# A two-layer conditioned transformer on one core: the first layer's turned maxima take a scores bank, and three steps of TensorE's order change places

## Chip, core and metric

The kernel runs on one core of a Trainium2 chip. The metric is the device time of one execution in microseconds (us), as a median of several executions. Times inside the execution are counted from the start of its span.

## What is computed

Sixteen sequences of 128 tokens with 128 features pass two layers. The first, to which the change belongs, is a transformer block with 16 heads of 8 features; the second has 16 heads of 64 and, in place of one feed-forward block, eight experts that each pick 256 of the 2048 tokens. Cut to the first layer:

```
h = layernorm(x) * (1 + scale1) + shift1          # scale, shift, gate from cond
Q, K, V = h @ Wq + bq, h @ Wk + bk, h @ Wv + bv   # 16 heads of 8
attn = softmax(Q K^T / sqrt(8));  o = attn V
x = x + gate1 * (o @ Wo + bo)
x = x + gate2 * (gelu(layernorm(x)*(1+scale2)+shift2 @ W1 + b1) @ W2 + b2)
```

All of it is kept, the exact softmax with its row maxima too.

## The kernel before

Each engine has its own instruction stream, written out by hand, and the streams meet only in semaphores: `wait_ge(S["name"], n)` holds an engine until the n-th event of that name. An engine runs its stream in order. The first layer's attention is a software pipeline over sequences, a function `step0(b, ...)` on every engine. Step b handles four sequences at once at different depths. In the names below n = b+1, f = b+2, t = b-1, u = b-2.

What one sequence goes through, by the names in the code:

- Front (f): `turn_x0` transposes the normalised rows, VectorE's `hidden0` scales and shifts them (hT), `project_k0`, `project_q0`, `project_v0` project. VectorE copies kb and kT, ScalarE copies qT, GpSimd masks Km and Qm by head.
- Rough scores (n): `scores0(n, 0)` and `scores0(n, 1)` compute bf16 scores, queries in the partitions, two PSUM banks each (banks 0 to 3). VectorE's `maxima0` reduces them to negated row maxima (mnP). `turn_max0` transposes these by a matmul against identb; the output lies in PSUM bank 4. ScalarE's `copy_max0` brings them to mnT.
- Exact scores (b): `scoresT0` computes float32 scores with the keys in the partitions into the banks 0 to 3 (four matmuls on a quarter of the rows each, two passes per matmul, so 8 records), `add_max0` adds the maxima from mnT by 16 small bf16 matmuls on quarters of the rows. ScalarE's four `exps` write EX. `values0(b, g)`, g = 0 to 3, multiplies by the values into bank 4, a 1 in a further column giving the sums. ScalarE's `copy_values` takes bank 4 to oTs.
- Back: `values_back(t)` transposes oTs into bank 7, VectorE's `scale_o0` divides (o0), `turn_o0` transposes o0, ScalarE's `bias_o0` adds the bias (o0T), `project_o0` multiplies by Wo, VectorE's `gate_o0` (aT) scales, `turn_a0` transposes, VectorE's `add_o0` adds to X.

TensorE's order in a step before is: scoresT0(b), add_max0(b), project_o0(u), project_v0(n), turn_x0(f), turn_a0(u), values0(b,0), scores0(n,0), values0(b,1), values0(b,2), scores0(n,1), values_back(t), values0(b,3), project_k0(f), turn_max0(n), project_q0(f), turn_o0(t). Because the turned maxima share bank 4 with the values, `turn_max0` waits for `copy_values(b)` (semaphore a_oT) besides the maxima. ScalarE's order is exps 0 to 3, copy_v0, copy_values, copy_max0, copy_qT, bias_o0(t). VectorE's order, which stays, is copy_kT, gate_o0(u), hidden0(f), add_o0(u), maxima0 twice, scale_o0(t), copy_kb(f), norm0, stats0.

Steps 2 to 13 run in a hardware loop on TensorE (`Fori`), the others are unrolled. After step 14 TensorE issues `front_ff(0)` (four transposes for the feed-forward block, which VectorE's `shift_ff(0)` waits for) and then step 15; VectorE threads feed-forward work between its steps from step 12 on. All `transposed` calls are recorded at line L311.

Of the kernel before, what the change touches and what calls it, by code (L numbers as in the profile page):

```python
# [8 lines left out]
B, N, D = 16, 128, 128  # L9
# [38 lines left out]
def cond_seq_kernel(nc, x, const, param, w_ada, wqkv0, wo, w1, w2, w_ada1, wqkv1, wout,  # L48
# [6 lines left out]
    ALU, ACT, AX = mybir.AluOpType, mybir.ActivationFunctionType, mybir.AxisListType  # L55

    ctx = ExitStack()
    with ctx:
# [10 lines left out]
        identb = sb("identb", [128, 128], bf16)  # L69
# [37 lines left out]
        mnP = sb("mnP", [128, 128], bf16)  # L107
        mnT = sb("mnT", [128, 128], bf16)
# [105 lines left out]
        PS = ctx.enter_context(nc.psum_tensor("PS", [128, 8, 512], f32))  # L214
# [31 lines left out]
        S = {n: sem(n) for n in names if n != "e_gx"}  # L246
# [4 lines left out]
        def later(i):  # L251

            return not isinstance(i, int) or i > 0
# [43 lines left out]
        def _(pe):  # L297
# [17 lines left out]

            def turn_max0(n):
                pe.wait_ge(S["a_m"], n * 2 + 2)
                if later(n):
                    pe.wait_ge(S["a_oT"], n * 1)
                nc.tensor.matmul(PS[:, 4, 0:128], mnP[:, :], identb[:, :], start=True, stop=True)\  # L320
                    .then_inc(S["a_mT"], 1)

            def add_max0(b):
                pe.wait_ge(S["a_mTs"], b * 1 + 1)
                for i in range(GH):
                    for g in range(NG):
                        mm = nc.tensor.matmul(PS[:, g, 128 * i:128 * i + 128], selb[quarter(g), i, :],  # L327
                                              mnT[quarter(g), :], start=False, stop=(i == GH - 1),
                                              skip_group_check=True)
                        if i == GH - 1:  # L330
                            mm.then_inc(S["a_sT"], 1)

            def scoresT0(b):
                pe.wait_ge(S["a_kT"], b * 1 + 1)
                pe.wait_ge(S["a_qm"], b * 1 + 1)
                for g in range(NG):
                    nc.tensor.matmul(bank(g), kT[quarter(g), :], Qm[quarter(g), :, :], start=True, stop=False,  # L337
                                     skip_group_check=True)

            def values0(b, g):  # L340
                pe.wait_ge(S["a_e"], b * NG + g + 1)
                if g == 0:
                    pe.wait_ge(S["a_v"], b * 1 + 1)
                    if later(b):
                        pe.wait_ge(S["a_oT"], b * 1)
                for h in range(GH):
                    mm = nc.tensor.matmul(PS[32 * h:32 * h + 32, 4, 128 * g:128 * g + 128],  # L347
                                          Vp[:, GH * g + h, :], EX[:, GH * g + h, :], start=True, stop=True,
                                          tile_position=(0, 32 * h))
                mm.then_inc(S["a_pv"], 1)  # L350
# [20 lines left out]
            def turn_o0(t):  # L371
                pe.wait_ge(S["a_o"], t * 1 + 1)
                transposed(PS[:, 7, 0:128], o0[:, :, :].rearrange("p h d -> p (h d)")).then_inc(S["a_oo"], 1)

            def project_o0(t):
                pe.wait_ge(S["a_o2"], t * 1 + 1)
                nc.tensor.matmul(PS[:, 7, 128:256], Wo[:, :], o0T[:, :], start=True, stop=True)\
                    .then_inc(S["a_wo"], 1)
# [22 lines left out]
            def project_v0(n):  # L401
                pe.wait_ge(S["a_qT"], n * 1 + 1)
                nc.tensor.matmul(PS[:, 5, 256:384], hT[:, :], Wqkv0[:, 256:384], start=True, stop=True)\
                    .then_inc(S["a_vp"], 1)

            def step0(b, attn, scored, front, tail, tail2):


                n, f, t, u = b + 1, b + 2, b - 1, b - 2
                if attn:  # L410
                    scoresT0(b)
                    add_max0(b)
                if tail2:
                    project_o0(u)
                if scored:
                    project_v0(n)
                if front:
                    turn_x0(f)
                if tail2:
                    turn_a0(u)  # L420
                if attn:
                    values0(b, 0)
                if scored:
                    scores0(n, 0)
                if attn:
                    values0(b, 1)
                    values0(b, 2)
                if scored:
                    scores0(n, 1)
                if tail:  # L430
                    values_back(t)
                if attn:
                    values0(b, 3)
                if front:
                    project_k0(f)
                if scored:
                    turn_max0(n)
                if front:
                    project_q0(f)
                if tail:  # L440
                    turn_o0(t)

            step0(-2, False, False, True, False, False)
            step0(-1, False, True, True, False, False)
# [41 lines left out]
            front_ff(0)  # L486
            step0(B - 1, True, False, False, True, True)
            pe.wait_ge(ld_w2, 64)
            project_o0(B - 2)
            hidden_ff(0, 0)  # L490
            turn_a0(B - 2)
# [322 lines left out]
        def _(act):  # L814
            act.wait_ge(ld_c, 64)
            nc.scalar.activation(sT[:, :], p("cT"), ACT.Exp, scale=-1.0).then_inc(pre_e, 1)

            def step0(b, attn, scored, front, tail):
                n, f, t = b + 1, b + 2, b - 1

                def exps(g):
                    act.wait_ge(S["a_sT"], b * NG + g + 1)
                    if later(b):
                        act.wait_ge(S["a_pv"], b * NG + g - NG + 1)
                    nc.scalar.activation(EX[:, GH * g:GH * g + GH, :].rearrange("p h n -> p (h n)"),  # L825
                                         bank(g), ACT.Exp, scale=float(1.0 / np.sqrt(np.float32(HD0))))\
                        .then_inc(S["a_e"], 1)

                def copy_qT():
                    act.wait_ge(S["a_qk"], f * 2 + 2)  # L830
                    if later(f):
                        act.wait_ge(S["a_qm"], f * 1)
                        act.wait_ge(S["a_s"], f * 2)
                    nc.scalar.activation(qT[:, :], PS[:, 5, 0:128], ACT.Identity, bias=p("bq"))\
                        .then_inc(S["a_qT"], 1)

                def copy_values():
                    act.wait_ge(S["a_pv"], b * NG + NG)
                    if later(b):
                        act.wait_ge(S["a_ot"], b * 1)  # L840
                    nc.scalar.activation(oTs[:, :], bank(4), ACT.Copy).then_inc(S["a_oT"], 1)

                def bias_o0():
                    act.wait_ge(S["a_oo"], t * 1 + 1)
                    if later(t):
                        act.wait_ge(S["a_wo"], t * 1)
                    nc.scalar.activation(o0T[:, :], PS[:, 7, 0:128], ACT.Identity, bias=p("bv"))\
                        .then_inc(S["a_o2"], 1)

                def copy_max0():  # L850
                    act.wait_ge(S["a_mT"], n * 1 + 1)
                    nc.scalar.activation(mnT[:, :], PS[:, 4, 0:128], ACT.Copy).then_inc(S["a_mTs"], 1)

                def copy_v0():
                    act.wait_ge(S["a_vp"], n * 1 + 1)
                    if later(n):
                        act.wait_ge(S["a_pv"], n * NG)
                    else:
                        act.wait_ge(pre_vpad, 1)
                    nc.scalar.activation(Vp[:, :, 0:HD0], PS[:, 5, 256:384].rearrange("p (h d) -> p h d", d=HD0),  # L860
                                         ACT.Copy).then_inc(S["a_v"], 1)

                if attn:
                    exps(0)
                    exps(1)
                    exps(2)
                    exps(3)
                if scored:
                    copy_v0()
                if attn:  # L870
                    copy_values()
                if scored:
                    copy_max0()
                if front:
                    copy_qT()
                if tail:
                    bias_o0()

            step0(-2, False, False, True, False)
            step0(-1, False, True, True, False)  # L880
            step0(0, True, True, True, False)
            with act.Fori(1, B - 2) as b:
                step0(b, True, True, True, True)
            step0(B - 2, True, True, False, True)
            step0(B - 1, True, False, False, True)

            def gelu(n, c):
                act.wait_ge(S["b_f1"], FC0 * n + c + 1)
# [95 lines left out]
                    .then_inc(pre_wr, 1)  # L984

            gelu(0, 0)
            step0(B, False, False, False, True)
            gelu(0, 1)
            act.wait_ge(ld_w1, 16)
            upper_weights(0)  # L990
# [846 lines left out]
```

## Time and profile before

| | |
|---|---|
| median of 3 runs | 583.9 us (583.25 to 586.3) |
| profiled execution | 583.93 us, its span 581.9 us |
| TensorE (PE) busy | 485.7 us, 83% of the span |
| VectorE (DVE) busy | 365.0 us, 63% |
| ScalarE (ACT) busy | 288.5 us, 50% |
| GpSimd (POOL) busy | 234.8 us, 40% |
| first layer's attention | from 12 us to about 137 us of the span |

The span runs from the first to the last instruction of the profiled execution; 2.0 us of the execution's time lie outside it. PE is TensorE's matmul side, PEld its weight load, which can run beside a matmul. A matmul's end is modelled, so two successive ones can overlap in the records.

### The profile page before, as it was taken

To read this page: it belongs to the slowest core of one execution; us is meant where nothing else is said; L and a number is where in the kernel's file an instruction comes from. 1 tells how busy PE (TensorE), PEld (TensorE's weight loads), DVE (VectorE), ACT (ScalarE), POOL (GpSimd) and SP (SyncE) were. 2 spreads that over 40 slices of the span, in tenths; PEclk is the share of its full clock that TensorE was granted. 3 is DMA by queue.
4 is the path that set the end of the run, shared out by engine and by line. 5 is a ranking of instruction groups with operands and counts; after the bars stand their busy time and mean duration, and the time that the engine had idled before them with its cause. 6 is when DMAs were issued, how large, how long until landed. Compare 5 with 4: busy or idle time off the path is not lost.

```text
span 581.9 us, 12964 instructions
## 1 busy us (share of the span) xinstructions
PE 485.7 (83%) x4245; PEld 365.3 (63%) x4245; DVE 365.0 (63%) x1002; ACT 288.5 (50%) x572; POOL 234.8 (40%) x280
## 2 busy tenths in 40 slices
PE   3788888977989899999999999999999964458770
PEld 2445554533445688888878888888888753436660
DVE  3687777876775576667766677666775447672220
ACT  1355555544346466766667666676666530004220
POOL 1443333432165334553345533455334010036854
PEclk9999999997998799999999999999999995579885
DMA  8500000000120000000000000000000013002322
GB/s 287 227 1 0 0 0 0 0 2 1 41 105 0 2 1 2 2 0 0 0 0 0 0 0 0 0 0 0 0 0 1 1 54 96 0 20 38 43 33 18
DMA packets 10920, 14.17 MB, mean 24 GB/s; under 512 B 913, under 2 KB 9489, under 8 KB 10513
## 3 DMA queue, kind: packets, MB, share of 16 engines
q1 hardware_dynamic: 8080, 11.71, 5.7%
q0 software_dynamic: 2816, 2.16, 2.9%
q8 instruction: 13, 0.21, 0.2%
q14 instruction: 11, 0.08, 0.0%
HBM read 10.66 MB, written 3.21 MB: 24 GB/s over the span
## 4 chain that ended last, share of the span: by engine, by line
PE 62%; issue 12%; DVE 11%; ACT 7%; POOL 3%; DMA 3%; SPq 0%; ACTq 0%; DVEq 0%; POOLq 0%
PE PS L311 11%; PE PS L561 7%; PE PS L532 5%; PE PS L643 4%; PE PS L571 3%; PE PS L347 3%; ACT qr L898 3%; PE PS L337 3%; PE PS L575 3%; PE PS L572 3%; PE PS L474 3%; PE PS L795 2%; PE PS L744 2%; PE PS L467 2%; POOL out L1764 2%
## 5 line engine op out<-in xcount | busy, mean ns | idle before, releaser
L1646 POOL TENSOR_TENSOR rq<-sse,mhalf 128x8 f32<-128x8 f32 x64 | 104.8, 1637 | 7.9 <-POOL sse L1642 5.7
L1257 DVE TENSOR_REDUCE ss<-sq 128x8 f32<-128x512 f32 x64 | 43.6, 682 | 49.9 <-ACT sq L901 49.8
L1642 POOL TENSOR_TENSOR sse<-ss,epsT 128x8 f32<-128x8 f32 x64 | 18.8, 294 | 131.5 <-DVE ss L1257 131.4
L561 PE MATMUL PS<-Va,EX 128*128 128x65 f32 x512 | 66.1, 278 | 3.2 <-issue 1.9
L561 PEld LDWEIGHTS PS<-Va,EX 128*128 128x128 f32 x512 | 63.5, 195 | 6.9 <-issue 3.4
L929 ACT ACTIVATE EX<-PS 128x512 f32<-128x512 f32 x64 | 36.5, 597 | 46.2 <-PE PS L537 45.8
L898 ACT ACTIVATE qr<-PS 128x512 f32<-128x512 f32 x64 | 38.9, 608 | 33.5 <-PE PS L575 33.5
L1026 ACT ACTIVATE gB<-PS,P 128x256 f32<-128x256 f32 x32 | 13.4, 470 | 70.3 <-PE PS L783 70.1
L1272 DVE TENSOR_REDUCE mnP<-PS 128x4 bf16<-128x512 f32 x64 | 42.4, 686 | 4.9 <-PE PS L618 2.2
L311 PE MATMUL PS<-K,qn 128*128 128x128 f32 x256 | 40.0, 279 | 5.8 <-ACT sq L901 4.0
L1265 DVE TENSOR_TENSOR qn<-qr,rq 128x512 f32<-128x512 f32 x64 | 42.3, 682 | 0.0
L825 ACT ACTIVATE EX<-PS 128x512 f32<-128x512 f32 x64 | 33.0, 603 | 16.6 <-PE PS L327 16.6
L1081 DVE TENSOR_REDUCE mnP<-PS 128x8 bf16<-128x1024 f32 x32 | 37.7, 1219 | 4.6 <-PE PS L359 4.4
L901 ACT ACTIVATE sq<-PS 128x512 f32<-128x512 f32 x64 | 39.3, 614 | 0.0
L1657 POOL TENSOR_TENSOR Km<-kb,K 128x512 bf16<-128x512 bf16 x16 | 17.0, 1063 | 53.6 <-DVE kb L1072 53.6
L532 PE MATMUL PS<-QT,KT 64*128 64x128 f32 x512 | 37.7, 287 | 0.0
L311 PEld LDWEIGHTS PS<-K,qn 128*128 128x128 f32 x256 | 27.9, 144 | 13.0 <-issue 7.4
L532 PEld LDWEIGHTS PS<-QT,KT 64*128 64x128 f32 x512 | 31.6, 190 | 5.0 <-issue 3.2
L1358 DVE RECIPROCAL rec<-PS 128x4 f32<-128x4 f32 x64 | 11.5, 180 | 36.5 <-PE PS L561 36.0
L571 PE MATMUL PS<-WqkvR,h 128*128 128x512 f32 x64 | 32.7, 511 | 2.0 <-DVE h L1245 2.0
L1752 POOL DMA_INDIRECT GX<-rows,idx x16 | 15.8, 988 | 44.0 <-DVE idx L1602 39.5
L643 PEld LDWEIGHTS PS<-Wout,o1T 128*128 128x128 f32 x256 | 30.9, 192 | 2.1 <-ACT o1T L937 0.9
(213 smaller groups left out, 1094.5 us busy)
## 6 DMA issues: line engine op xcount, KB each, us to landing
FC<-in_fc SPq DMA_DIRECT2D x2, 2048.0 KB, 10.9
FC<-in_wqkv SPq DMA_DIRECT2D x1, 1536.0 KB, 7.9
rows<-R SPq DMA_DIRECT2D x1, 1088.0 KB, 5.4
out<-X SPq DMA_DIRECT2D x1, 1024.0 KB, 5.1
X<-in_x SPq DMA_DIRECT2D x1, 896.0 KB, 7.4
W<-in_w SPq DMA_DIRECT2D x2, 256.0 KB, 7.9
Wout<-in_wout SPq DMA_DIRECT2D x1, 512.0 KB, 8.9
B2S<-in_b2s SPq DMA_DIRECT2D x1, 512.0 KB, 9.7
```

Of the source, the lines that this page charges most:

```text
L311: return nc.tensor.transpose(o, i, ident)
L532: nc.tensor.matmul(PS[:, g % 2, 128 * i:128 * i + 128], KT[rows64(h), h // 2, :], QT[rows64(h), h // 2, :], start=(i == 0), stop=False, sk ...
L561: mm = nc.tensor.matmul(PS[:, 5 + g % 2, w * i:w * i + w], EX[:, GH * g + i, :], Va[:, head1(g, i), :], start=True, stop=True)
L571: nc.tensor.matmul(o, h[:, 0, :], WqkvR[:, w], start=True, stop=False)
L643: mm = nc.tensor.matmul(PS[:, at, 0:128], o1T[:, i, :], Wout[:, i, :], start=(i == 0), stop=(i == HP - 1))
L898: nc.scalar.activation(qr[:, j, :], bank(4 - j % 2), ACT.Copy).then_inc(S["c_qr"], 1)
L901: nc.scalar.activation(sq[:, j % 2, :], bank(4 - j % 2), ACT.Square, scale=1.0 / float(np.sqrt(np.float32(HD1)))).then_inc(S["c_sq"], 1)
L1081: V.tensor_reduce(mnP[:, :].rearrange("p (g r) -> p g r", r=32)[:, 2 * q:2 * q + 2, 0:GH], PS[:, 2 * q:2 * q + 2, :].rearrange("p g (h k) ...
L1257: V.tensor_reduce(ss[:, j, :], sq[:, j % 2, :].rearrange("p (h d) -> p h d", d=HD1), AX.X, ALU.add)\
L1265: V.tensor_tensor(qn[:, j, :].rearrange("p (h d) -> p h d", d=HD1), qr[:, j, :].rearrange("p (h d) -> p h d", d=HD1), rq[:, j, :].unsqueez ...
L1272: V.tensor_reduce(mnP[:, 32 * g:32 * g + GH], bank(SB[g % 2]).rearrange("p (h k) -> p h k", h=GH), AX.X, ALU.max, negate=True).then_inc(S[ ...
L1646: Q.tensor_tensor(o, ve, mhalf[:, 0:w], ALU.pow).then_inc(s_out, 1)
```

## The change

`turn_max0` writes to PSUM bank 0 in place of bank 4 and loses its wait for a_oT. Since the next exact scores overwrite bank 0, the wait for mnT (a_mTs) moves from `add_max0` ahead of `scoresT0`, and ScalarE's `copy_max0` comes ahead of `copy_values`. `turn_o0(u)` leaves the end of the step before and stands between `scoresT0` and `add_max0`; ScalarE's `bias_o0(u)` accordingly stands ahead of the exps. `project_o0(u)` goes behind `project_v0(n)`. `scores0(n,0)` goes ahead of `values0(b,0)`. ScalarE's loop begins one step later.

```diff
             def turn_max0(n):
                 pe.wait_ge(S["a_m"], n * 2 + 2)
-                if later(n):
-                    pe.wait_ge(S["a_oT"], n * 1)
-                nc.tensor.matmul(PS[:, 4, 0:128], mnP[:, :], identb[:, :], start=True, stop=True)\
+                nc.tensor.matmul(PS[:, 0, 0:128], mnP[:, :], identb[:, :], start=True, stop=True)\
                     .then_inc(S["a_mT"], 1)
 
             def add_max0(b):
-                pe.wait_ge(S["a_mTs"], b * 1 + 1)
                 for i in range(GH):
...
             def scoresT0(b):
+                pe.wait_ge(S["a_mTs"], b * 1 + 1)
                 pe.wait_ge(S["a_kT"], b * 1 + 1)
                 pe.wait_ge(S["a_qm"], b * 1 + 1)
...
                 if attn:
                     scoresT0(b)
+                if tail2:
+                    turn_o0(u)
+                if attn:
                     add_max0(b)
+                if scored:
+                    project_v0(n)
                 if tail2:
                     project_o0(u)
-                if scored:
-                    project_v0(n)
                 if front:
                     turn_x0(f)
                 if tail2:
                     turn_a0(u)
-                if attn:
-                    values0(b, 0)
                 if scored:
                     scores0(n, 0)
                 if attn:
+                    values0(b, 0)
                     values0(b, 1)
                     values0(b, 2)
...
                     turn_max0(n)
                 if front:
                     project_q0(f)
-                if tail:
-                    turn_o0(t)
...
             step0(B - 1, True, False, False, True, True)
             pe.wait_ge(ld_w2, 64)
+            turn_o0(B - 2)
             project_o0(B - 2)
...
-            def step0(b, attn, scored, front, tail):
-                n, f, t = b + 1, b + 2, b - 1
+            def step0(b, attn, scored, front, tail2):
+                n, f, u = b + 1, b + 2, b - 2
...
                 def bias_o0():
-                    act.wait_ge(S["a_oo"], t * 1 + 1)
-                    if later(t):
-                        act.wait_ge(S["a_wo"], t * 1)
+                    act.wait_ge(S["a_oo"], u * 1 + 1)
+                    if later(u):
+                        act.wait_ge(S["a_wo"], u * 1)
...
                 def copy_max0():
                     act.wait_ge(S["a_mT"], n * 1 + 1)
-                    nc.scalar.activation(mnT[:, :], PS[:, 4, 0:128], ACT.Copy).then_inc(S["a_mTs"], 1)
+                    nc.scalar.activation(mnT[:, :], PS[:, 0, 0:128], ACT.Copy).then_inc(S["a_mTs"], 1)
...
+                if tail2:
+                    bias_o0()
                 if attn:
                     exps(0)
                     exps(1)
...
                     exps(3)
                 if scored:
                     copy_v0()
+                    copy_max0()
                 if attn:
                     copy_values()
-                if scored:
-                    copy_max0()
                 if front:
                     copy_qT()
-                if tail:
-                    bias_o0()
...
             step0(0, True, True, True, False)
-            with act.Fori(1, B - 2) as b:
+            step0(1, True, True, True, False)
+            with act.Fori(2, B - 2) as b:
                 step0(b, True, True, True, True)
             step0(B - 2, True, True, False, True)
             step0(B - 1, True, False, False, True)
+            step0(B, False, False, False, True)
...
             gelu(0, 0)
-            step0(B, False, False, False, True)
+            step0(B + 1, False, False, False, True)
             gelu(0, 1)
```

## Rows read from the trace of the kernel before

**Rows 1.** Busy time by stretch: bounds and length, each engine's busy us, granted clock, DMA.

```profile
40.40:109.40 69.00, 61.20 (x760) 35.23 (x761) 51.90 (x131) 37.27 (x91) 27.95 (x41) 1.00 0.00 0
...
130.00:138.00 8.00, 6.26 (x18) 2.97 (x15) 4.99 (x17) 2.87 (x4) 3.56 (x5) 0.50 0.00 1
172.00:180.00 8.00, 6.45 (x12) 3.70 (x13) 5.08 (x16) 2.17 (x4) 4.71 (x5) 0.57 0.00 0
```

**Rows 2.** The chain that ended last: start, us, what; steps 0, 3, 8 and 12.

```profile
26.50 0.05 issue
...
40.39 1.14 PE PS L337 x8
...
80.45 0.60 ACT oTs L841
...
102.60 1.14 PE PS L337 x8
```

**Rows 3.** Timeline of one step (8): start, us, engine, line, operands, count, idle before.

```profile
74.96 1.14 PE L337 MATMUL PS<-Qm,kT 32*128 32x512 f32 x8
75.89 0.43 PE L327 MATMUL PS<-mnT,selb 32*128 32x128 bf16 x16
76.25 0.49 PE L377 MATMUL PS<-o0T,Wo 128*128 128x128 f32 x2
76.40 2.06 ACT L825 ACTIVATE EX<-PS 128x512 f32<-128x512 f32 x4 [0.96 <-PE PS L327]
76.58 0.39 PE L403 MATMUL PS<-Wqkv,hT 128*128 128x128 f32 x2
76.90 0.41 DVE L1097 TENSOR_SCALAR aT<-PS,P,adaT 128x128 f32<-128x128 f32 x1
77.37 0.33 PE L311 MATMUL PS<-K,aT 128*128 128x128 f32 x1
77.62 0.43 PE L347 MATMUL PS<-EX,Vp 128*32 128x128 f32 x8
77.86 0.29 DVE L1103 TENSOR_TENSOR X<-PS,X 128x128 f32 x1
77.98 0.39 PE L359 MATMUL PS<-Km,qT 32*128 32x512 bf16 x2
78.41 2.36 DVE L1081 TENSOR_REDUCE mnP<-PS 128x8 bf16<-128x1024 f32 x2 [0.26 <-PE PS L359]
78.88 0.39 PE L359 MATMUL PS<-Km,qT 32*128 32x512 bf16 x2
80.14 0.49 PE L392 MATMUL PS<-hT,Wqkv 128*128 128x128 f32 x2
81.19 0.22 PE L320 MATMUL PS<-identb,mnP 128*128 128x128 bf16 x1 [0.56 <-ACT oTs L841]
81.44 0.28 ACT L852 ACTIVATE mnT<-PS 128x128 bf16<-128x128 f32 x1 [0.40 <-PE PS L320]
81.87 0.71 PE L337 MATMUL PS<-Qm,kT 32*128 32x512 f32 x4
```

**Rows 4.** Timeline of the first steps: the turned maxima of step 0, turn_o0 ahead of step 2.

```profile
26.55 0.23 PE L320 MATMUL PS<-identb,mnP 128*128 128x128 bf16 x1 [0.78 <-DVE mnP L1081]
...
26.99 1.14 PE L337 MATMUL PS<-Qm,kT 32*128 32x512 f32 x8
...
33.22 0.27 PE L311 MATMUL PS<-K,o 128*128 128x128 f32 x1
...
33.42 1.14 PE L337 MATMUL PS<-Qm,kT 32*128 32x512 f32 x8
```

**Rows 5.** Timeline of steps 14 and 15: shift_ff(0), gate_o0(13), turn_a0(13).

```profile
123.08 1.36 DVE L1203 TENSOR_SCALAR hB<-PS,adaT 128x128 f32<-128x128 f32 x4 [0.86 <-PE PS L311]
...
126.89 0.38 DVE L1097 TENSOR_SCALAR aT<-PS,P,adaT 128x128 f32<-128x128 f32 x1
...
127.33 0.33 PE L311 MATMUL PS<-K,aT 128*128 128x128 f32 x1 [2.57 <-DVE aT L1097]
```

## The prediction

> **What bounds the kernel now.** I read the views in this order: the busy time by stretch, the chain that ended last, then the timeline of single steps of the first layer. By stretch, TensorE is busy for 61.20 of 69.00 us in the steady steps, at the full granted clock (1.00, so 2.4 GHz), and VectorE for 51.90 [rows 1]. Neither is full: an order of waits sets the step. The chain of waits gives the step's length: scoresT0 of step 3 starts at 40.39 and that of step 12 at 102.60, so nine steps take 62.21 us, 6.91 us each, without scatter [rows 2]. Within a step the chain runs along TensorE's stream to values0(b,3), over ScalarE's copy of the values (80.45, 0.60 us) and back to turn_max0 [rows 2]. That copy ends at 81.05. The maxima which turn_max0 turns had ended at 78.41 + 2.36 = 80.77, and turn_max0 starts at 81.19 [rows 3]. In step 0, where there is no wait for the copy, turn_max0 follows the maxima's end by 0.05 us [rows 2, 4]. So the wait on the shared bank costs 81.19 - (80.77 + 0.05) = 0.37 us per step.
>
> The reader should also see that this wait is one link of a loop: rough scores, maxima, turned maxima, exact scores, added maxima, then the back of sequence u, and only then the next rough scores. What counts is the length of the whole loop after the change, not the one link.
>
> **The step before, on one scale.** I count from the start s of scoresT0 (L337, 74.96) [rows 3]: add_max0 (L327) s+0.93, project_o0 (L377) s+1.29, project_v0 (L403) s+1.62, gate_o0 (aT) on VectorE s+1.94, turn_a0 s+2.41, values0(0) s+2.66, add_o0 on VectorE s+2.90 to 3.19, scores0(0) s+3.02, maxima (L1081) s+3.45 to 5.81, turn_max0 (L320) s+6.23, next scoresT0 s+6.91.
>
> **Part by part.**
>
> *The lost wait:* -0.37 us, if TensorE is free then (checked below).
>
> *The wait for mnT ahead of scoresT0.* From turn_max0 to the copy's start are 81.44 - 81.19 = 0.25 us, the copy lasts 0.28, and TensorE starts 0.14 us after a copy of ScalarE that it waits for (81.19 against 81.05): 0.67 us [rows 2, 3]. Before, from turn_max0 to scoresT0 were 81.87 - 81.19 = 0.68 us, filled by project_q0, turn_o0 and the loop's return [rows 3]. So 0.00 in the loop. But where nothing was long in between, it costs: in step 0 the two stood 26.99 - 26.55 = 0.44 us apart, so +0.2 us there [rows 4]. Queued behind this wait are the add_max0 matmuls, and behind them exps, kT and Qm: the whole step. The earlier copy_max0 delays copy_values and copy_qT by about 0.9 us; values_back and project_v0 need them only in the next step, over 1.5 us later, so nothing.
>
> *turn_o0 between scoresT0 and add_max0.* No row shows a full 128-row transpose between matmuls on quarters. Below, one transpose followed by another kind of work holds TensorE for 33.42 - 33.22 = 0.20 us [rows 4], and turn_a0 for 77.62 - 77.37 = 0.25 us [rows 3]; A gain is excluded, since TensorE gets one piece of work more ahead of add_max0; 0.15 is my lower end, if a quarter of it falls where scoresT0's last quarters drain (its records run to s+1.14 while add_max0 starts at s+0.93, an overlap of 0.21 us). Above, a full-height matmul may have to wait until all quarters are through, so those 0.21 us come on top: 0.25 + 0.21 = 0.46. I take 0.28, near the two rows, which are the same kind of instruction ahead of another kind, and a little for the drain. It is paid ahead of everything else: +0.28 us per step. Its former place, ahead of the next scoresT0, gives nothing back, as that time is now the wait for mnT.
>
> Here a rule speaks against the change. By the Trainium skill ("TensorE: Matmul & The Clock Gate", section on packing small matmuls) a weight load overlaps matmuls in flight only when its row group differs. By that rule a full-height turn_o0 would keep its load and its neighbour's exposed. The trace agrees only in part: project_o0, of full height, starts at 76.25 while add_max0's records run to 76.32 [rows 3].
>
> *bias_o0 behind it.* turn_o0 starts near s+0.95; ScalarE takes it up 0.3 us later, needs some 0.36 us for the 128x128 copy with bias (mnT's copy of the same size takes 0.28 without one [rows 3]) and TensorE could start project_o0 at about s+1.75 to s+1.88. The exps can start at s+1.7 at the earliest anyway (before s+1.44 [rows 3], plus 0.28). So it costs nothing by 0.02 to 0.1 us; if turn_o0 slips further, both slip with it.
>
> *project_v0 ahead of project_o0.* It holds TensorE as long as project_o0, which has the same two passes of 128 columns: 76.58 - 76.25 = 0.33 us [rows 3]. gate_o0, turn_a0 and all behind wait for project_o0: +0.33 us.
>
> *scores0(0) ahead of values0(0).* values0(0) took 77.98 - 77.62 = 0.36 us in between [rows 3]. But VectorE now binds: gate_o0, hidden0 and add_o0 stand ahead of the maxima, and add_o0 ends 3.19 - 1.94 = 1.25 us after gate_o0's start. Before, the maxima started 3.45 - 1.94 = 1.51 us after it. So -0.26 us, not -0.36. exps(1) does not bind: half of 2.06 us behind s+1.72 is s+2.8, rough scores start at s+3.27.
>
> Sum for a steady step: -0.37 + 0.00 + 0.28 + 0.33 - 0.26 = -0.02 us. As a schedule: add_max0 s+1.21, project_v0 s+1.57, project_o0 s+1.90, gate_o0 s+2.55, turn_a0 s+3.02, scores0(0) s+3.27, add_o0 to s+3.80, maxima s+3.80 to 6.16, turn_max0 s+6.21, next scoresT0 s+6.88: 0.03 less than before.
>
> *Is TensorE free in time?* Before, project_k0 starts 80.14 - 78.88 = 1.26 us after scores0(1), and scores0(1) 0.90 us after scores0(0). Now values0(0) is in that stretch too: 0.90 + 0.36 = 1.26, so scores0(1) at s+4.53 (the second maxima need it at s+4.95 - 0.43 = s+4.52) and project_k0 at s+5.79. Its two passes take 0.3, so turn_max0 could start at s+6.1. The cover is 0.1 us; a step in which it is gone loses just that.
>
> **The ends.** All other steps differ from the steady one. Step 0: +0.2 as above. Step 1 has no back part: the lost wait -0.37, the wait for mnT +0.15 (unrolled, no loop return), order -0.05: -0.3. Steps 2 to 11: 10 x -0.03 = -0.3. Steps 12 to 14, partly unrolled, lie near zero for the same reasons; I put +0.1 for all three. After step 14 the chain goes over front_ff(0) to shift_ff(0) at 123.08, which VectorE had been waiting for by 0.86 us, and from there along VectorE to gate_o0(13) at 126.89, for which TensorE waits 2.57 us [rows 5]. front_ff(0) comes earlier by the lost wait and by turn_o0, which no longer stands ahead of it: -0.37 - 0.20 = -0.6 us, and turn_o0(13) hides in the 2.57 us. Behind that the order is the same as before. Total: +0.2 - 0.3 - 0.3 + 0.1 - 0.6 = -0.9 us. Nothing later waits for a clock of its own but TensorE's, so it passes to the end.
>
> The profiled execution took 583.93 us (span 581.9), which is the median of the runs, 583.9. So 583.0 us.
>
> **Rivals.**
>
> *The clock falls elsewhere.* After the idle 2.57 us at 127.33 [rows 5], TensorE runs at 0.50 (1.2 GHz) from 130 to 138, and again at a mean of 0.57 from 172 to 180 [rows 1]. With turn_o0 in step 15 and VectorE's work earlier, the idle time falls to about 2.0 us. If the clock then stays up, half of the 6.26 busy us would go at most, of which some lies beside VectorE's 4.99: about 2.4 us. With the forecast's -0.9 that is 580.6 us. For it: the idle gap does shrink. Against: 130 to 138 keeps its other gaps. The same may go wrong the other way. Together with a cheap turn_o0 (0.15 in place of 0.28, 13 x -0.13 = -1.7) it is the faster side. Chance 0.19.
>
> *turn_o0 stands exposed between the quarters.* If its load and add_max0's cannot run beside matmuls, it costs some 0.28 + 0.27 = 0.55 us (one transpose's length of 0.27 more [rows 4]), and bias_o0 and with it exps and project_o0 slip too: 13 x 0.27 = +3.5, so 586.5 us. Its price decides: above 0.28 + 0.9/13 = 0.35 us per step the kernel is slower than before, above 0.28 + 3.8/13 = 0.57 by more than 0.5%. Against it: project_o0 behind add_max0 [rows 3]. It is what the Trainium skill's rule above would make of the step. Chance 0.13.
>
> *Nothing moves at all:* the maxima no longer wait on the bank but on TensorE, whose stream to project_k0 got longer by the 0.28 and the 0.33. Then a step stays at 6.91 or gains back only the end's 0.6: 583.3 us. Chance 0.18; that leaves 0.50 for the forecast.
>
> **How the numbers follow.** The forecast's own range is 583.0 with turn_o0 between 0.15 and 0.46 in 13 steps (2 to 14), so -1.7 and +2.3: 581.3 to 585.3. To hold 8 in 10 it must take in half of each outer rival: 580.6 to 586.1. What can be told from no change is 0.5%, 2.9 us, so below 581.0 or above 586.8. Of the clock rival 0.15 and of the forecast 0.03 lie below: faster 0.18. Of the exposed turn_o0 0.07 and of the clock rival, where the low stretch grows, 0.03 lie above: slower 0.10. Same 0.72.
>
> **What the profile after would show.** The gap from the maxima's end to turn_max0 falls from 0.42 to 0.05 us (the lost wait is real). scoresT0 starts 0.67 us behind turn_max0, released by mnT. add_max0 starts 1.15 to 1.3 us after scoresT0, not 0.93 (the price of turn_o0; over 1.4 the second rival is true). gate_o0 starts near s+2.55; the maxima follow add_o0 on VectorE and no longer scores0. scoresT0 recurs every 6.88 us. gate_o0(13) follows the last maxima 0.6 us sooner. I am wrong if the step falls to 6.7 or rises to 7.1, or if the low clock's stretch behind 128 us is gone or doubled.

## The result: a small gain, of the steady steps and of TensorE's clock

| | before | after |
|---|---|---|
| median of the 7 runs each | 583.9 us | 582.67 us |
| profiled execution (span) | 583.93 us (581.9) | 583.27 us (581.3) |
| ratio after to before | | 0.995, 95% interval 0.9928 to 0.9972 |
| the same two kernels in a second session (median of 17 and of 12 runs) | 583.97 us | 580.86 us, ratio 0.9954, interval 0.9927 to 0.9982 |
| steady step of the first layer | 6.91 us | 6.76 us |

By the medians the gain is 1.2 us where 0.9 was forecast, by the means of the same seven runs 2.0 us. By the recorded ratio it is 2.9 us (1.6 to 4.2), and the second session's ratio agrees (2.7 us; its medians differ by 3.1). So it is more than the forecast's sum, and it lies right at the 0.5% that was named as the border. Single executions of one kernel differ by as much as that, in part for a reason that the profile shows at the layer's start.

First the stretches, which answer to [rows 1]: busy us per engine, then the granted clock.

```profile
40.40:109.40 69.00, 64.33 (x776) 35.85 (x774) 52.55 (x134) 37.44 (x93) 28.04 (x40) 1.00 0.00 0
130.00:138.00 8.00, 6.85 (x22) 3.13 (x22) 4.89 (x18) 2.93 (x4) 3.35 (x5) 0.50 0.00 1
172.00:180.00 8.00, 6.32 (x16) 3.73 (x16) 5.44 (x17) 2.63 (x5) 4.97 (x6) 0.79 0.00 0
```

TensorE is busy for 64.33 of 69 us now, 61.20 before: less of the step is waiting. The low clock from 130 to 138 us is still there. From 172 to 180 us the mean granted clock is 0.79 in place of 0.57; what that is worth stands at this section's end.

The chain that ended last, against [rows 2] (start, us, what):

```profile
35.26 1.14 PE PS L335 x8
42.03 1.14 PE PS L335 x8
...
102.84 1.14 PE PS L335 x8
```

Step 3 starts at 42.03 and step 12 at 102.84: 60.81 us for nine steps, 6.76 each. But step 3 comes 1.64 us later than before's 40.39. What the steady steps win was first lost.

One steady step, against [rows 3]. In it L335 is scoresT0, L324 add_max0, L401 project_v0, L375 project_o0, L357 the rough scores, L345 the values, L318 turn_max0:

```profile
75.22 0.23 PE L318 MATMUL PS<-identb,mnP 128*128 128x128 bf16 x1
...
75.81 0.31 PEld L335 LDWEIGHTS PS<-Qm,kT 32*128 32x128 f32 x8 [0.28 <-ACT mnT L851]
75.81 1.14 PE L335 MATMUL PS<-Qm,kT 32*128 32x512 f32 x8
...
76.88 0.14 PEld L311 LDWEIGHTS PS<-K,o 128*128 128x128 f32 x1 [0.76 <-issue]
76.88 0.33 PE L311 MATMUL PS<-K,o 128*128 128x128 f32 x1
77.14 0.23 PEld L324 LDWEIGHTS PS<-mnT,selb 32*128 32x128 bf16 x16
77.14 0.40 PE L324 MATMUL PS<-mnT,selb 32*128 32x128 bf16 x16
77.33 0.37 ACT L846 ACTIVATE o0T<-PS,P 128x128 f32<-128x128 f32 x1 [0.82 <-PE PS L311]
...
77.47 0.49 PE L401 MATMUL PS<-Wqkv,hT 128*128 128x128 f32 x2
...
77.75 0.30 PEld L375 LDWEIGHTS PS<-o0T,Wo 128*128 128x128 f32 x2
77.80 0.44 PE L375 MATMUL PS<-o0T,Wo 128*128 128x128 f32 x2
...
78.39 0.41 DVE L1097 TENSOR_SCALAR aT<-PS,P,adaT 128x128 f32<-128x128 f32 x1 [0.37 <-PE PS L375]
...
79.13 0.39 PE L357 MATMUL PS<-Km,qT 32*128 32x512 bf16 x2
79.36 0.29 DVE L1103 TENSOR_TENSOR X<-PS,X 128x128 f32 x1 [0.20 <-PE PS L311]
...
79.44 0.86 PE L345 MATMUL PS<-EX,Vp 128*32 128x128 f32 x24
79.57 2.35 DVE L1081 TENSOR_REDUCE mnP<-PS 128x8 bf16<-128x1024 f32 x2
...
80.24 0.39 PE L357 MATMUL PS<-Km,qT 32*128 32x512 bf16 x2
```

The reader should see five things. turn_max0 no longer waits for a copy. The exact scores wait for mnT, and start 0.59 us after turn_max0. turn_o0 starts 1.07 us after them, and add_max0 1.33 us (0.93 before). The maxima follow add_o0 on VectorE. All 24 matmuls of the values 0 to 2 are one row.

The weight loads show what turn_o0 does there. Before, add_max0's loads were these:

```profile
75.47 0.14 PEld L327 LDWEIGHTS PS<-mnT,selb 32*128 32x128 bf16 x4 [0.20 <-issue]
...
75.90 0.25 PEld L327 LDWEIGHTS PS<-mnT,selb 32*128 32x128 bf16 x12 [0.29 <-issue]
```

Four of them were done while the exact scores (74.96 to 76.10) still ran; now turn_o0's load starts only with its matmul at 76.88, and all 16 of add_max0's start at 77.14. By the Trainium skill ("TensorE: Matmul & The Clock Gate", section on packing small matmuls) a load overlaps matmuls in flight only when its row group differs; a full-height load differs from none, and at turn_o0 the trace agrees. Later in the same step it does not: project_o0's load, of full height too, starts at 77.75, while the records of project_v0's matmuls run to 77.96.

Last the start and the end of the layer, against [rows 4] and [rows 5]:

```profile
27.31 0.29 PE L318 MATMUL PS<-identb,mnP 128*128 128x128 bf16 x1
...
28.06 2.09 PE L335 MATMUL PS<-Qm,kT 32*128 32x512 f32 x8
...
122.86 1.36 DVE L1203 TENSOR_SCALAR hB<-PS,adaT 128x128 f32<-128x128 f32 x4 [0.33 <-PE PS L311]
...
126.67 0.38 DVE L1097 TENSOR_SCALAR aT<-PS,P,adaT 128x128 f32<-128x128 f32 x1
...
127.11 0.47 PE L311 MATMUL PS<-K,aT 128*128 128x128 f32 x1 [2.01 <-DVE aT L1097]
```

The exact scores of step 1 take 2.09 us where before's took 1.14: the array still runs at half speed (1.2 GHz) there. The profile's clock column reads 1.00 in this stretch (24 to 31 us), but the durations of one and the same instruction decide. Before, the speed came up during step 0.

turn_a0(13), with its wait of 2.01 us, takes 0.47 us here and took 0.33 before: the clock falls earlier now. The rows behind it show what becomes of the lead. L347 and L345 are values0 of step 15, L1097 is gate_o0(14), L1220 adds a feed-forward result to X in VectorE. Before:

```profile
127.59 0.86 PE L347 MATMUL PS<-EX,Vp 128*32 128x128 f32 x24
...
133.81 0.38 DVE L1097 TENSOR_SCALAR aT<-PS,P,adaT 128x128 f32<-128x128 f32 x1
...
170.77 0.68 DVE L1220 TENSOR_TENSOR X<-PS,X 128x512 f32<-128x512 f32 x1
...
187.60 0.68 DVE L1220 TENSOR_TENSOR X<-PS,X 128x512 f32<-128x512 f32 x1
```

After:

```profile
127.51 1.51 PE L345 MATMUL PS<-EX,Vp 128*32 128x128 f32 x24
...
133.84 0.38 DVE L1097 TENSOR_SCALAR aT<-PS,P,adaT 128x128 f32<-128x128 f32 x1
...
170.90 0.68 DVE L1220 TENSOR_TENSOR X<-PS,X 128x512 f32<-128x512 f32 x1
...
186.56 0.68 DVE L1220 TENSOR_TENSOR X<-PS,X 128x512 f32<-128x512 f32 x1
```

The lead at gate_o0(13) is 0.22 us (126.67 against 126.89). At gate_o0(14) it is gone, at 170.90 the changed kernel is 0.13 us behind, and at 186.56 it is 1.04 us ahead. So the 0.66 us between these two profiled executions do not come from the steps, whose gain was taken back by the slow start and the earlier fall of the clock. They come from TensorE's clock between 171 and 187 us, in a part of the kernel that the change does not touch: that stretch took 16.83 us before and 15.66 after, at a granted clock of 0.80 against 0.89, with VectorE and ScalarE equally busy (10.75 and 10.76 us, 7.54 both). Of the other twelve profiles below, only the one with the bank alone has the long form (16.88); the rest lie from 15.3 to 15.7, the filled kernel before with 15.53 among them. Whether the long form belongs to the kernel before or comes by the execution is not shown, as that kernel was profiled only once.

### The profile page after: what moved, and what is told of

Same layout as the page of the kernel before. It is cut to its first block, busy times and chain, and to the rows that moved or that the text cites. A ratio compares the mean times of both kernels' runs of the same rounds, so it can differ in the third digit from the quotient of the medians.

```text
span 581.3 us, 12953 instructions
## 1 busy us (share of the span) xinstructions
PE 490.9 (84%) x4245; PEld 366.7 (63%) x4245; DVE 364.0 (63%) x1002; ACT 288.2 (50%) x572; POOL 235.1 (40%) x280
## 4 chain that ended last, share of the span: by engine, by line
PE 64%; issue 11%; DVE 9%; ACT 7%; POOL 4%; DMA 3%; SPq 0%; ACTq 0%; DVEq 0%; POOLq 0%
PE PS L311 11%; PE PS L560 7%; PE PS L531 5%; PE PS L642 4%; PE PS L570 3%; PE PS L335 3%; PE PS L345 3%; ACT qr L898 3%; PE PS L574 3%; PE PS L571 3%; PE PS L472 2%; PE PS L465 2%; POOL out L1764 2%; PE PS L743 2%; PE PS L357 2%
```

## Experiments

Each steady step below is the distance of successive scoresT0 rows in the profiled execution; times and ratios are against runs of the kernel before on the same chip. Medians of before differ between sessions (583.6 to 586.0), so only ratios and steps are compared across them.

**Bank alone.** Before, with

```diff
-                if later(n):
-                    pe.wait_ge(S["a_oT"], n * 1)
-                nc.tensor.matmul(PS[:, 4, 0:128], mnP[:, :], ...
+                nc.tensor.matmul(PS[:, 0, 0:128], mnP[:, :], ...
             def add_max0(b):
-                pe.wait_ge(S["a_mTs"], b * 1 + 1)
...
             def scoresT0(b):
+                pe.wait_ge(S["a_mTs"], b * 1 + 1)
...
                     copy_v0()
+                    copy_max0()
                 if attn:
                     copy_values()
-                if scored:
-                    copy_max0()
```

and with copy_max0 reading bank 0.

> The kernel before with the bank alone changed: turned maxima in bank 0, the wait for mnT ahead of the exact scores, copy_max0 ahead of copy_values; turn_o0, project_o0 and the rough scores stay where they were. Theory (the step's chain): turn_max0 follows the maxima by 0.05 us, but turn_o0 at the step's end must now wait for o0, which VectorE finishes 0.49 us after the maxima, so the next exact scores start 0.54 + 0.36 = 0.90 us after the maxima in place of 1.10: a steady step of 6.7 us, 0.2 less than before, 2.5 us in all, about 581 us. Rival (the lost wait gives its whole 0.37 us): a step of 6.54 us, about 579 us. Rival (the time only turns into another wait): a step of 6.91 us, 583.9 us.

Measured: a step of 6.92 us; ratio 1.0006 (0.9986 to 1.0025). The last rival holds, my number does not. The timeline:

```profile
89.91 0.23 PE L318 MATMUL PS<-identb,mnP 128*128 128x128 bf16 x1 [0.20 <-DVE mnP L1078]
...
90.06 0.29 DVE L1088 TENSOR_TENSOR o<-PS,rec 128x128 f32<-128x128 f32 x1
...
90.40 0.33 PE L311 MATMUL PS<-K,o 128*128 128x128 f32 x1
...
90.97 1.14 PE L335 MATMUL PS<-Qm,kT 32*128 32x512 f32 x8 [0.23 <-issue]
```

turn_max0 comes 5.86 us after its scoresT0 (84.05) in place of 6.23, so the 0.37 us are won. Then turn_o0 waits for o0 (done at 90.35), and the loop's return, which ran in the shadow of earlier work before (0.36 us from turn_o0 to the exact scores), stands behind it in the open: 0.57 us. From the maxima's end to the exact scores it is 1.12 us, before it was 1.10: the wait has turned into two others of the same length.

**Order of the rough scores alone.** Before, with

```diff
-                    values0(b, 0)
...
                     scores0(n, 0)
                 if attn:
+                    values0(b, 0)
                     values0(b, 1)
```

> The kernel before with only the rough scores moved: scores0(n,0) ahead of values0(b,0). Theory (the parts act only together): VectorE's maxima end some 0.3 us earlier, but turn_max0 still waits for copy_values, which hangs on values0(b,3), and that does not move, since the same matmuls stand ahead of it in another order: a steady step of 6.9 us, the time of before within 0.2%. Rival (each part gives its own share): 0.26 to 0.33 us less per step, 6.6 us, 3.4 to 4.3 us in all.

Measured: 6.68 us (83.07 to 89.74); ratio 0.9962 (0.9928 to 0.9996). A miss for the theory. The chain of this kernel:

```profile
85.80 0.32 PE PS L359 x2
86.12 0.79 PE PS L347 x24
86.91 0.32 PE PS L359 x2
...
88.42 0.60 ACT oTs L840
89.02 0.14 issue
89.16 0.22 PE PS L320
```

The chain does run over copy_values, as argued. But the same matmuls in another order are not equally long: in the chain of the profile before, the values took 0.35 us for 8 and 0.57 us for 16 with rough scores between them; the 24 in one piece take 0.79. The three lengths lie on one line, 0.13 us for a group and 0.0275 us for each matmul. One group less is 0.13 us, and with the closer start of the next exact scores (0.58 us after turn_max0, 89.16 to 89.74, not 0.68) it makes the 0.23 us.

**Bank and order.** Both edits on before, turn_o0 at the step's end.

> The kernel before with the bank and the rough scores moved, turn_o0, bias_o0 and project_o0 where they were before. Theory: the maxima end 0.3 us earlier, turn_max0 follows by 0.05 us, turn_o0 waits for o0 and the loop's return stands exposed behind it (0.57 us from turn_o0 to the exact scores, as with the bank alone), so the exact scores start 1.1 us after the maxima as before: a step of 6.6 us, 4 us less than before, so even 2 us less than the changed kernel. Rival (turn_o0 has to leave the loop's end for anything to be gained): 6.9 us, the time of before.

Measured: 6.57 us; ratio 0.9935 (0.9896 to 0.9974). The theory holds. Beside order alone the bank is worth 0.11 us now. With the order alone the exact scores start 1.21 us after the maxima's end, over copy_values; with both it is 1.11 us, over o0 and the loop's return. In the kernel before, the way over copy_values took 1.10 us, no longer than that, so there the bank had nothing to give.

**All but the order.** The changed kernel with scores0(n,0) behind values0(b,0) again (the order edit above, reversed).

> The changed kernel with the rough scores put back behind values0(b,0); bank, turn_o0 and project_o0 stay changed. Theory (the order of the rough scores carries the gain, the moved turn_o0 and project_o0 cost more than the bank gives): the maxima start 1.5 us after gate_o0 again in place of 1.18, a steady step of 7.0 to 7.1 us, longer than before's 6.91, 585 to 586.5 us where before takes 584. Rival (the order is worth only TensorE's 0.15 us, as united values matmuls save): 6.9 us, the time of before.

Measured: 7.11 us, 0.20 more than before; ratio 1.0025 (0.9999 to 1.0051). Its maxima start 1.52 us after gate_o0:

```profile
78.35 0.41 DVE L1098 TENSOR_SCALAR aT<-PS,P,adaT 128x128 f32<-128x128 f32 x1 [0.37 <-PE PS L375]
...
79.87 2.36 DVE L1082 TENSOR_REDUCE mnP<-PS 128x8 bf16<-128x1024 f32 x2 [0.26 <-PE PS L357]
```

So the order is worth 0.35 us per step in the changed kernel, and the other three parts together lose 0.20.

**turn_o0 ahead of the exact scores.** The changed kernel with

```diff
-                if attn:
-                    scoresT0(b)
                 if tail2:
                     turn_o0(u)
                 if attn:
+                    scoresT0(b)
                     add_max0(b)
```

> The changed kernel with turn_o0(u) ahead of the exact scores in place of behind them, all else as changed. Theory (turn_o0 costs 0.40 us between the exact scores and the added maxima, because it stands exposed there): add_max0 starts 0.93 us after scoresT0 again in place of 1.33; turn_o0 waits for o0, so scoresT0 starts about 0.74 us after the maxima in place of 0.64; a steady step of 6.45 to 6.5 us in place of 6.76, 3.6 us less in all than the changed kernel: 577.5 to 580 us. Rival (turn_o0 costs the same 0.2 to 0.4 us wherever it stands on this chain): a step of 6.7 to 6.8 us, the changed kernel's time.

Measured: 6.49 us; 579.97 us against 584.33, ratio 0.9925 (0.9901 to 0.9948). The theory holds; its links are met within 0.05 us:

```profile
67.65 0.33 PE L311 MATMUL PS<-K,o 128*128 128x128 f32 x1
...
67.91 1.14 PE L335 MATMUL PS<-Qm,kT 32*128 32x512 f32 x8
...
68.44 0.11 PEld L324 LDWEIGHTS PS<-mnT,selb 32*128 32x128 bf16 x4 [0.22 <-issue]
68.87 0.40 PE L324 MATMUL PS<-mnT,selb 32*128 32x128 bf16 x16
```

add_max0 is back at 0.96 us behind the exact scores, with four of its loads done ahead. Standing first in the loop's body in place of last, turn_o0 has the loop's return ahead of it, where TensorE waits for o0 anyway. It takes 0.26 us to the exact scores, but about half of that lies in the wait for mnT: the scores start 0.79 us after the maxima's end, in the changed kernel 0.65.

**turn_o0 twice.** The changed kernel, the transpose issued a second time into PSUM bank 7, columns 384 to 511.

> The changed kernel with turn_o0's transpose issued twice, the first into an unused quarter of bank 7. Theory (of the 0.40 us that add_max0 starts later, 0.15 is the transpose's own time, the pitch of values_back's four, and 0.25 the emptying and refilling of the array around it): the second costs only 0.15 us per step, 6.90 us. Rival (each transpose costs the whole 0.40): a step of 7.15 us.

Measured: 6.87 us (0.11 more), ratio 0.9979 (0.9952 to 1.0006). Of the 0.40 us, then, 0.11 is the transpose itself and 0.29 comes from its place between two groups of matmuls on quarters: turn_o0 starts 0.14 us later behind the exact scores than add_max0 did, and the remaining 0.15 us lie between it and add_max0.

**project_o0 first, twice tried.** The changed kernel, and the kernel with turn_o0 ahead, each with

```diff
+                if tail2:
+                    project_o0(u)
                 if scored:
                     project_v0(n)
-                if tail2:
-                    project_o0(u)
```

> The changed kernel with project_o0(u) ahead of project_v0(n) again, turn_o0 staying between the exact scores and the added maxima. Theory (there project_v0 only fills the wait for bias_o0, which is ready 0.05 to 0.1 us before): project_o0 starts at most 0.05 us earlier, a steady step of 6.7 to 6.75 us in place of 6.76. Rival (project_v0 costs its 0.33 us there too): 6.43 us.

> The changed kernel with turn_o0(u) ahead of the exact scores and project_o0(u) ahead of project_v0(n) again. Theory (project_v0 stands on the chain to gate_o0, 0.33 us, as o0T is ready early once turn_o0 is): gate_o0 0.3 us earlier than with turn_o0 ahead alone, a steady step of 6.15 to 6.25 us in place of 6.49, 576 to 577 us. Rival (exps 0 and 1 bind next, as the rough scores overwrite their banks; or TensorE is simply full): 6.3 to 6.5 us, 578 to 580 us.

Measured: in the changed kernel 6.76 us, nothing (ratio 0.9943, 0.9915 to 0.997, as the changed kernel's own); with turn_o0 ahead 6.27 us in place of 6.49, 576.87 us against 585.97, ratio 0.9862 (0.9811 to 0.9914). In the changed kernel bias_o0's result comes only then:

```profile
77.48 0.49 PE L375 MATMUL PS<-o0T,Wo 128*128 128x128 f32 x2 [0.20 <-ACT o0T L846]
```

That is 1.94 us after its scoresT0 (75.54), against 1.99 with project_v0 ahead. So project_v0 cost at most 0.05 us there: it filled the wait for bias_o0. The price belongs to turn_o0's place. Where turn_o0 is early, project_v0 is in the way, though for 0.22 us and not for 0.33.

**TensorE's clock at the start.** Four matmuls more ahead of the first turned maxima, in the changed kernel, in the kernel before, and in the changed kernel with turn_o0 ahead and project_o0 first:

```diff
-            def step0(b, attn, scored, front, tail, tail2):
+            def step0(b, attn, scored, front, tail, tail2, fill=0):
...
+                for _ in range(fill):
+                    nc.tensor.matmul(PS[:, 7, :], identb[:, :], selb[:, :, :], start=True, stop=True)
                 if scored:
                     turn_max0(n)
...
-            step0(-1, False, True, True, False, False)
+            step0(-1, False, True, True, False, False, fill=4)
```

> The changed kernel with four more matmuls (128x512, bf16, into the unused bank 7) ahead of the turned maxima of sequence 0, where TensorE waits 1.7 us; their result is never read. Theory (the executions near 583.4 us are those in which TensorE's clock rises only in step 1, those near 581.0 us those in which it rises in step 0): the clock is up in step 0, two-pass projections take 0.49 us and not 0.80 us from there, the exact scores of step 2 start near 33 us and not at 35.3 us, and all executions lie within 580.5 to 581.7 us. Rival (the spread comes from a later stage): scoresT0 of step 2 moves, but the times stay spread over 581 to 584 us.

> The same four matmuls in the kernel before. Theory: the slower executions near 586.2 us vanish and all lie within 582.8 to 584.2 us; the difference to the filled changed kernel is 2.5 us, which is 13 steps of 0.15 us and 0.5 us at the layer's end. Rival: a spread up to 586 us stays, and the difference of the two filled kernels is under 1.2 us.

> The same kernel with the four matmuls of filling ahead of the turned maxima of sequence 0 besides. Theory: the clock is up in step 0, 2 us less than without: 574 to 575 us, and a narrower spread. Rival: the later low stretch of the clock, between 128 and 140 us, grows in exchange, and the gain is under 1 us.

And the changed kernel unaltered:

> The changed kernel once more, unaltered. Theory (in an execution either step 0 or only step 1 brings TensorE's clock up, by chance of its timing, and that is worth 2.6 us): its times fall into a group near 581 us and one near 583.4 us again, the steady step of the profiled execution is 6.76 us, and scoresT0 of step 2 starts near 33 us if the profiled time is near 581 and near 35.3 us if it is near 583.4. Rival (the late clock belongs to the changed kernel): all executions in one group, and scoresT0 of step 2 at 35.3 us whatever the time.

Measured: filled changed kernel 580.42 us (five of six runs within 579.98 to 581.38, one at 577.44), ratio 0.9913 (0.9889 to 0.9937); filled before 582.69, ratio 0.9966 (0.9951 to 0.9981), but still spread over 580.88 to 585.07; filled best kernel 574.89, ratio 0.9844 (0.9797 to 0.9891), by the medians of six runs each 2.0 us less than unfilled. The medians of the two filled kernels differ by 2.3 us, near the expected 2.5. In the filled changed kernel steps 0 and 1 take 12.99 us (19.55 to 32.54); in the first profile of the changed kernel 15.62 (19.64 to 35.26). The unaltered kernel's second profile, of an execution of 580.85 us, fell on the other side:

```profile
20.03 2.09 PE L335 MATMUL PS<-Qm,kT 32*128 32x512 f32 x8
...
22.48 0.51 PE L401 MATMUL PS<-Wqkv,hT 128*128 128x128 f32 x2
27.23 1.14 PE L335 MATMUL PS<-Qm,kT 32*128 32x512 f32 x8
...
33.28 1.14 PE L335 MATMUL PS<-Qm,kT 32*128 32x512 f32 x8
```

Against the profile of 583.27 us, step 2 starts at 33.28 in place of 35.26, turn_a0(13) at 125.11 in place of 127.11, and the executions differ by 2.42 us; the steady step is 6.76 in both. So the 2.0 us of the start pass through to the end, and the late clock does not belong to the changed kernel: it comes and goes with the execution. Of the other ten profiles of unfilled kernels, six show half speed throughout step 0 and into step 1 and four do not, the kernel before among the latter. The two neat groups that I expected are not there: eleven of the second session's runs lie from 578.55 to 583.32 with no gap wider than 1.6 us, and one at 586.77. The clock at the start explains about 2 us of the spread, the clock between 171 and 187 us about 1 us; the rest stays open.

The same profile against that of the kernel before: turn_a0(13) is 2.22 us earlier (127.33 there), the X of 168.90 us 1.87 us earlier (170.77 there), and the execution is 3.08 us shorter. So where both executions had the clock early, the layer's gain is 2.2 us, of which 1.9 are left at 170 us, and about 1 us more comes from the clock behind that.

The profiled steps in one place:

| kernel | steady step, us | ratio to before |
|---|---|---|
| before | 6.91 | 1 |
| bank alone | 6.92 | 1.0006 |
| order alone | 6.68 | 0.9962 |
| bank and order | 6.57 | 0.9935 |
| all but the order | 7.11 | 1.0025 |
| changed | 6.76 | 0.995 |
| changed, project_o0 first | 6.76 | 0.9943 |
| changed, turn_o0 twice | 6.87 | 0.9979 |
| changed, turn_o0 ahead | 6.49 | 0.9925 |
| the same, project_o0 first | 6.27 | 0.9862 |
| the same, filled | 6.27 | 0.9844 |

The kernel in the last line but one beats before and after: 13 steps of 0.64 us are 8.3 us; the medians differ by 9.1.

## Why the prediction was right, and where its sum was off

*What the change comes to.* The forecast was a small gain that is mostly eaten on the way, 583.0 us; the median is 582.67. The likeliest case was the right one, but that the number fits so closely is in part luck: the profiled execution won 0.12 us per step more than forecast, lost 2.1 us at the start to the clock, and won 1.2 us back from it behind 171 us. The steady step was put at -0.03 us and is -0.15; the terms of the sum:

| term | forecast | measured |
|---|---|---|
| lost wait on bank 4 | -0.37 | -0.37 (bank alone, scoresT0 to turn_max0 5.86 against 6.23) |
| turn_max0 to scoresT0 | 0.00 | -0.09 (0.59 against 0.68) |
| add_max0 later, behind turn_o0 | +0.28 | +0.40 |
| add_max0 to project_o0 | +0.33 | +0.30 |
| project_o0 to gate_o0 | 0 | -0.06 |
| gate_o0 to the maxima | -0.26 | -0.33 |
| sum | -0.02 | -0.15 |

*The mis-sized terms.* turn_o0's price is the largest, 0.40 and not 0.28, within the bounds given (0.15 to 0.46); 0.29 of it comes from its place. It also lies above the 0.35 us from which, by the forecast's own sum, the kernel would have been slower than before. That it is faster all the same is due to three smaller errors the other way: 0.09 us from turn_max0 to scoresT0, 0.06 from project_o0 to gate_o0 and 0.07 from gate_o0 to the maxima. The wait for mnT was taken at 0.14 us from ScalarE's end to TensorE's start, from a row in which the copy's release went to turn_max0; for the exact scores the chain shows 0.04. And VectorE reaches the maxima 1.18 us after gate_o0's start, not 1.25.

*TensorE free in time.* I had turn_max0 possible 0.1 us before the maxima are done, with project_k0 2.52 us behind the first rough scores. The matmuls of the values in one piece shorten this to 2.37, so the cover held (turn_max0 starts 0.06 us after the maxima's end at 75.16). It was thin: the chain after runs over project_k0, so TensorE's stream and the maxima are ready at almost the same time.

*bias_o0.* "Nothing, by 0.02 to 0.1 us" was right: 0.05 (project_o0 first, in the changed kernel).

*project_v0.* The 0.33 us stand in the sum, but their cause was named wrongly: not project_v0 in the way, but bias_o0's result behind the late turn_o0. Put project_v0 behind project_o0 and the step stays at 6.76 us.

*The ends.* After step 14 shift_ff(0) starts 0.83 us after the maxima's end (122.03), before 1.34: -0.51, forecast -0.6. TensorE's idle time ahead of turn_a0(13) fell from 2.57 to 2.01 us as forecast. That lead did not pass on whole, as the forecast had it: with the clock falling earlier, 0.25 us of it were lost by gate_o0(14) (7.17 us after gate_o0(13), 6.92 before). Steps 0 and 1 were to lose or gain next to nothing and lost 2.1 us in the first profile (15.62 us against 13.48), which is the clock; with the clock up early they take 12.99 (filled) or 13.25 (20.03 to 33.28).

*The rivals.* The clock rival had the right term in the wrong place. I looked at the low stretch behind 128 us, which stayed and began a little earlier, and held the clock of the start for given. That one is worth about 2 us. A likely reason why seven runs give a gain of 1.2 us by the medians and twelve others one of 3.1 is how many executions had it late; this is not shown, as only one execution of each set was profiled. The second low stretch, of 172 to 180 us, which the forecast had named, moved by more than 1 us. The exposed turn_o0 came half true: 0.40 us lie midway between the 0.28 of the forecast and the 0.55 of the rival. That nothing moves is the fate of the bank alone.

## What to carry to other kernels

A wait that is taken away on a chain of many short links is worth what the next link lets through: here all of it went to o0 and the loop's return, and only an edit elsewhere made it pay. In this kernel full-height work was dear between matmuls on row groups, and equal shapes were cheaper together: a transpose of 0.11 us cost 0.40 between quarters, and 24 alike matmuls were 0.13 us shorter in one piece than in two. Where a loop returns, put first what waits for a late result, not last, so that the return runs in a wait that is there anyway. And before a difference of total times is put down to a change, compare the same instruction in both profiles at several places: here the profiled executions differ by 0.66 us, and none of that had been won up to 171 us.

## What the runs showed of the hardware

- The loop's return on TensorE costs up to 0.57 us from the last matmul to the next when that one had itself waited, and 0.36 us when work was queued ahead of it. Unrolled, the same two cases took 0.31 us (bank alone, 35.25 to 35.56) and 0.20 us.
- A full-height transpose between matmuls on quarters of the rows: 0.40 us, a second one beside it 0.11.
- TensorE comes out of the start at half or at full speed in step 1 by the execution: exact scores of 2.09 or 1.14 us, about 2 us in all.
- TensorE's half speed between 171 and 187 us lasted longer in two of the fourteen profiles: 16.83 and 16.88 us from one X of L1220 to the next, 15.3 to 15.7 us in the others.
- With four otherwise useless matmuls of 0.4 to 0.5 us each in a wait of 1.7 us the best kernel took 574.89 us, without them 576.87 (medians of six runs each, 573.5 to 575.87 and 572.82 to 579.35).
